# Queries and keys of an attention layer projected two heads to a lane, and side pieces of a scan pipeline at new places

**Trace summary.** One profiled execution on the slowest core, in us unless ns is written; L12 is line 12 of the kernel. 1 busy time (PEld: TensorE's weight loads), 2 busy tenths in 40 slices (PEclk: granted clock), 3 DMA queues, 4 the chain that ended last, 5 costly groups with the idle time before them and its releaser, 6 DMA issues.

```text
span 3552.5 us, 64204 instructions
## 1 busy us (share of the span) xinstructions
PE 3160.0 (89%) x22014; PEld 2619.3 (74%) x22014; DVE 2692.7 (76%) x3450; ACT 2872.2 (81%) x6599; POOL 2672.8 (75%) x3086
## 2 busy tenths in 40 slices
PE   7578788999999999999999999999999999997875
PEld 3466677778787878788787878787887878785653
DVE  0476788879797978889797979788897979792631
ACT  1577978899998989898999989899889989883522
POOL 0396988979797888889797978888897988890500
PEclk8798999999999999999999999999999999997966
DMA  4122222212122221222121222222221212220100
GB/s 167 47 64 68 73 74 72 81 62 83 61 81 64 79 68 59 78 69 83 61 83 64 81 62 76 71 65 78 64 85 59 84 61 73 66 71 14 42 0 8
DMA packets 131907, 240.02 MB, mean 68 GB/s; under 512 B 15007, under 2 KB 30495, under 8 KB 131184
## 3 DMA queue, kind: packets, MB, share of 16 engines
q1 hardware_dynamic: 131584, 235.92, 21.5%
HBM read 230.78 MB, written 5.08 MB: 66 GB/s over the span
## 4 chain that ended last, share of the span: by engine, by line
PE 45%; ACT 28%; DVE 13%; POOL 6%; issue 5%; DMA 0%; POOLq 0%; DVEq 0%; ACTq 0%; SPq 0%
ACT decay L681 11%; PE ps_b L615 9%; PE ps_y L643 9%; DVE hst L720 6%; ACT dbut L691 5%; PE ps_v L819 4%; PE ps_x L819 4%; POOL g L735 4%; PE ps_x L825 4%; PE ps_x L1307 3%; PE ps_x L1332 3%; PE ps_v L825 2%; POOL dbut L700 2%; PE ps_v L870 2%; ACT L776 1%
## 5 line engine op out<-in xcount | busy, mean ns | idle before, releaser
L735 POOL TENSOR_TENSOR g<-hst,c_bc 128x512 f32<-128x512 f32 x1536 | 1973.2, 1285 | 480.2 <-PE ps_y L643 389.8
L720 DVE TENSOR_TENSOR_SCAN hst<-decay,ps_b 128x512 f32<-128x512 f32 x1536 | 1829.2, 1211 | 407.8 <-PE ps_b L615 248.1
L681 ACT ACTIVATE decay<-delta,acoef 128x256 f32<-128x256 f32 x3072 | 1379.1, 499 | 29.9 <-DVE hst L720 29.3
L615 PE MATMUL ps_b<-ident,dbut 128*128 128x128 f32 x6144 | 944.2, 277 | 136.6 <-POOL dbut L700 65.7
L643 PE MATMUL ps_y<-ident,g 128*128 128x128 f32 x6144 | 943.7, 277 | 22.1 <-ACT u L1026 18.4
L700 POOL TENSOR_SCALAR dbut<-dut,bcm 128x256 f32<-128x256 f32 x1536 | 772.8, 503 | 200.0 <-ACT dut L927 200.0
L615 PEld LDWEIGHTS ps_b<-ident,dbut 128*128 128x128 f32 x6144 | 707.1, 142 | 208.1 <-issue 110.2
L643 PEld LDWEIGHTS ps_y<-ident,g 128*128 128x128 f32 x6144 | 734.3, 142 | 145.1 <-issue 50.4
L691 ACT ACTIVATE dbut<-dut,bcm 128x256 f32<-128x256 f32 x1536 | 767.1, 500 | 12.7 <-PE ps_b L615 10.0
L1387 ACT ACTIVATE pT<-ps_x 128x1024 f32<-128x1024 f32 x128 | 129.9, 1015 | 71.6 <-PE ps_x L1342 70.2
L1332 PE MATMUL ps_x<-qT,kT 18*128 18x256 f32 x1024 | 158.2, 429 | 19.6 <-ACT pT L1387 17.2
(11 more groups left out here) (194 smaller groups left out, 3752.5 us busy)
## 6 DMA issues: line engine op xcount, KB each, us to landing
c_bc<-c_rows SPq DMA_DIRECT2D x768, 256.0 KB, 3.2
ada_w<-in_ada_w_dram SPq DMA_DIRECT2D x1, 5120.0 KB
weights<-in_weights_dram SPq DMA_DIRECT2D x1, 4832.0 KB, 35.5
x<-in_x_dram SPq DMA_DIRECT2D x16, 256.0 KB, 2.7
rows_bc<-mod_rows SPq DMA_DIRECT2D x16, 256.0 KB, 3.4
gate<-mod_rows SPq DMA_DIRECT2D x32, 128.0 KB, 3.8
out_dram<-x SPq DMA_DIRECT2D x16, 256.0 KB, 3.6
wc<-in_wc_dram SPq DMA_DIRECT2D x1, 2048.0 KB, 20.8
```

Source lines behind the costliest of these rows:

```text
L615: last = nc.tensor.matmul(ps_b[:, u % 2, e * T + t * P:e * T + (t + 1) * P], dbut[:, u % NDBU, t, e * P:(e + 1) * P], ident[:, :], is_tran ...
L681: last = nc.scalar.activation(decay[:, u % (DA_AHEAD + 2), e, :], delta[s][:, eb, :], ACT.Exp, scale=acoef[:, s, eb, n:n + 1])
L720: nc.vector.tensor_tensor_scan(line(hst[:, u % NHST, :, :].rearrange("p e t -> p (e t)")), line(decay[:, u % (DA_AHEAD + 2), :, :].rearran ...
L735: nc.gpsimd.tensor_tensor(g[:, u % NG, :, :], hst[:, u % NHST, :, :], c_bc[:, k % NCB * CHUNK + n % CHUNK, :].unsqueeze(1) .broadcast_to([ ...
```

**Starting point.**

- time, median of 3 runs: 3549.85 us (3549.77 to 3554.39)
- the profiled execution's own time: 3554.28 us
- its span in the profile: 3552.5 us
- TensorE busy: 3160.0 us, 89%
- ScalarE busy: 2872.2 us, 81%
- VectorE busy: 2692.7 us, 76%
- GpSimd busy: 2672.8 us, 75%
- mean granted TensorE clock: 0.951 of full speed

**Computes.**

```python
def _L2_cond_ref(x, emb, src_mask, ...):
    xn = layer_norm(x, norm_w, norm_b)
    q = (xn @ q_w + q_b).reshape(B, T, 16, 16)
    k = (xn @ k_w + k_b).reshape(B, T, 16, 16)
    att = jnp.einsum('bnhl,bmhl->bnmh', q, k)
    att = att + (1.0 - src_mask.reshape(B, 1, T, 1)) * -1000000.0
    att = jax.nn.softmax(att, axis=2)
    v = ((xn @ v_w + v_b) * src_mask[:, :, None]).reshape(B, T, 16, 16)
    y = jnp.einsum('bnmh,bmhl->bnhl', att, v).reshape(B, T, 256)
    ...
    return x + h
```

**Change tried.** The weights of queries and keys are packed without padding: a block of 128 rows holds eight heads, two to a lane of 32. ScalarE writes each query block twice, times a column (lanes2) that is one for the channels of one of the two heads and zero for the other's; VectorE does the same with the keys. The rows that carry mask and maximum stand in the half of the lane that is zero. The mask row, with the key bias, is kept in four blocks (keyrows), filled by four transfers instead of one. The scores contract over 32 rows instead of 17 and 18. The numbers in all thirteen stages of PLACES change (two stages are shown); SPECIAL holds the old numbers for the turns -1 to 1 and 14 to 18, with the l2a lists shortened by the pieces that are gone, so that the new ones hold in turns 2 to 13.

```diff
-               wq2=(DB, 4 * P), wk2=(DB, 4 * P), wv2=(DB, D), wo2=(DB, D),
+               wq2=(DB, D), wk2=(DB, D), wv2=(DB, D), wo2=(DB, D),
...
     "l2a": {
-        "PE": (49, 50, 51, 52, 53, 53, 54, 55, 58, 59, 59, 61, 63, 67, 70, 72, 75, 81, 84, 89, 95),
-        "ACT": (47, 49, 53, 53, 61),
-        "DVE": (46, 49, 55, 61, 63, 65, 70, 72, 74, 81, 83, 88, 95, 97),
-        "SP": (-32, 63),
+        "PE": (49, 50, 51, 54, 55, 57, 59, 61, 63, 66, 70, 72, 76, 85, 89, 91, 95),
+        "ACT": (46, 49, 57, 61),
+        "DVE": (46, 48, 58, 60, 63, 64, 70, 72, 74, 84, 89, 91, 95, 97),
+        "SP": (-18, 64),
     },
     "l2b": {
-        "PE": (2, 4, 11, 13, 13, 19, 19, 24, 24, 28, 30, 31, 34, 34, 35, 38, 39, 40, 42),
-        "ACT": (3, 14, 17, 23, 27, 27, 32, 36, 39, 40),
-        "DVE": (31, 42),
+        "PE": (4, 7, 12, 13, 15, 19, 21, 22, 22, 26, 32, 32, 34, 34, 36, 36, 38, 39, 39),
+        "ACT": (7, 14, 20, 23, 25, 26, 32, 35, 38, 39),
+        "DVE": (29, 40),
     },
...
+                    for hb in range(4):
+                        nc.scalar.activation(keyrows[:, hb, :], keyrows[:, hb, :], ACT.Identity,
+                                             bias=c["bk2"][:, hb:hb + 1]).then_inc(S["keys_made"], 1)
...
-            sp.dma_start(keymask[DH2:P:LANE, :], mask_rows[0, b, :].partition_broadcast(P // LANE)).then_inc(S["key_in"], 16)
+            for hb in range(4):
+                sp.dma_start(keyrows[KEY_AT[hb % 2]:P:LANE, hb, :],
+                             mask_rows[0, b, :].partition_broadcast(P // LANE)).then_inc(S["key_in"], 16)
...
-            for k in range(4):
+            for k in range(2):
                 yield next(at)
                 if k == 0:
                     pe.wait_ge(S["xt_sb_c"], nth("xt_sb_c", b, 1))
-                if k >= 2:
-                    pe.wait_ge(S["q_sb"], nth("q_sb", b, k - 1))
                 for j in range(2):
-                    last = project(bank(ps_x, (1, 0, 1, 0)[k], 2)[:, j, :], (w["wq2"], w["wk2"])[k // 2],
-                                   (2 * (k % 2) + j) * P, P, xt_x, DB)
+                    last = project(bank(ps_x, 1 - k, 2)[:, j, :], (w["wq2"], w["wk2"])[k], j * P, P, xt_x, DB)
...
-                        last = nc.tensor.matmul(bank(ps_x, j, TB)[:, q, :], qT[r:r + DH2 + 1, hb, q * P:(q + 1) * P],
-                                                kT[r:r + DH2 + 1, hb, :], start=True, stop=True)
+                        last = nc.tensor.matmul(bank(ps_x, j, TB)[:, q, :], qT[r:r + LANE, hb, q * P:(q + 1) * P],
+                                                kT[r:r + LANE, hb, :], start=True, stop=True)
...
-                        last = nc.tensor.matmul(bank(ps_x, j % 2, 2)[:, j // 2, :], kT[r:r + DH2 + 2, hb, m * P:(m + 1) * P],
-                                                qT[r:r + DH2 + 2, hb, :], start=True, stop=True)
+                        last = nc.tensor.matmul(bank(ps_x, j % 2, 2)[:, j // 2, :], kT[r:r + LANE, hb, m * P:(m + 1) * P],
+                                                qT[r:r + LANE, hb, :], start=True, stop=True)
...
-            for k in range(2):
-                yield next(at)
-                act.wait_ge(S["qk_full"], nth("qk_full", b, k + 1))
-                for j in range(2):
-                    hb = 2 * k + j
-                    last = nc.scalar.activation(qT[:, hb, :], bank(ps_x, 1 - k, 2)[:, j, :], ACT.Identity,
-                                                bias=c["bq2"][:, hb:hb + 1])
-                last.then_inc(S["q_sb"], 1)
+            yield next(at)
+            act.wait_ge(S["qk_full"], nth("qk_full", b, 1))
+            for hb in range(4):
+                last = nc.scalar.activation(qT[:, hb, :], bank(ps_x, 1, 2)[:, hb // 2, :], ACT.Identity,
+                                            scale=c["lanes2"][:, hb % 2:hb % 2 + 1], bias=c["bq2"][:, hb:hb + 1])
+            last.then_inc(S["q_sb"], 1)
...
-                    nc.vector.scalar_tensor_tensor(out=kT[:, hb, :], in0=bank(ps_x, 1 - k, 2)[:, j, :],
-                                                   scalar=c["bk2"][:, hb:hb + 1], in1=keymask[:, :], op0=ALU.add,
+                    nc.vector.scalar_tensor_tensor(out=kT[:, hb, :], in0=bank(ps_x, 0, 2)[:, k, :],
+                                                   scalar=c["lanes2"][:, j:j + 1], in1=keyrows[:, hb, :], op0=ALU.mult,
                                                    op1=ALU.add).then_inc(S["k_sb"], 1)
```

More of the change, by code:

```diff
@@ L58 @@
 LANE = 32
+KEY_AT = (DH2, 0)
 PERIOD = 96
@@ L99 @@
     "l0_in": {
[L100 to L103, removed]
+        "PE": (12, 15, 23, 28, 29, 34, 36, 41, 42, 42),
+        "ACT": (5, 11, 15, 27, 31, 40, 42),
+        "DVE": (-1, 8, 11),
+        "SP": (-9, 38),
     },
     "prep0": {
[L106 to L109, removed]
+        "PE": (46, 47, 49, 53, 60, 69, 70, 74),
@@ L110 @@
+        "ACT": (48, 52, 55, 56, 59, 64, 64, 64, 68, 69, 70, 74),
+        "DVE": (59, 66, 67),
+        "SP": (58, 303),
     },
     "prep1": {
[L112 to L115, removed]
+        "PE": (46, 48, 64, 67, 78, 92, 94, 96),
+        "ACT": (63, 67, 72, 73, 76, 80, 80, 80, 93, 94, 94, 95),
+        "DVE": (78, 82, 87),
+        "SP": (97, 131),
     },
     "l0_mx": {
-        "PE": (85, 86, 90, 91, 96),
@@ L119 @@
-        "ACT": (88, 93, 114),
+        "PE": (88, 90, 92, 93, 96),
+        "ACT": (92, 94, 145),
     },
     "l0_post": {
-        "PE": (43, 46, 74, 76, 79, 82, 82, 84),
-        "DVE": (45, 76, 84),
+        "PE": (43, 46, 75, 76, 80, 82, 83, 86),
+        "DVE": (46, 76, 85),
     },
     "l1_post": {
[L126 to L129, removed]
+        "PE": (1, 2, 3, 4, 6, 6, 8, 9, 12),
+        "ACT": (8,),
+        "DVE": (2, 3, 11),
@@ L130 @@
+        "SP": (-15, 155),
     },
     "l1_in": {
-        "PE": (6, 6, 10, 10, 16, 17, 22, 22, 25, 26, 28),
-        "ACT": (6, 9, 13, 18, 23, 28),
-        "DVE": (5, 7, 11, 13, 13, 15, 16, 19, 20, 21, 22),
+        "PE": (6, 8, 10, 10, 16, 17, 25, 27, 28, 28, 31),
+        "ACT": (2, 11, 12, 20, 29, 31),
+        "DVE": (-2, 6, 6, 13, 14, 15, 16, 21, 23, 23, 25),
     },
     "prep2": {
-        "PE": (28, 31, 32, 34, 38, 43, 45, 46),
-        "ACT": (32, 32, 37, 37, 37, 40, 40, 41, 44, 44, 44, 45),
@@ L139 @@
[L139 to L140 removed]
+        "PE": (31, 32, 33, 34, 37, 43, 44, 46),
+        "ACT": (32, 33, 35, 36, 36, 40, 40, 41, 44, 44, 44, 45),
+        "DVE": (38, 42, 43),
+        "SP": (52, 125),
     },
     "l2a": {
[L143 to L146 removed]
+        "PE": (49, 50, 51, 54, 55, 57, 59, 61, 63, 66, 70, 72, 76, 85, 89, 91, 95),
@@ L152 @@
     },
     "l2_tail": {
-        "PE": (43, 43, 43, 44),
-        "ACT": (42, 43),
-        "DVE": (42, 43, 45),
+        "PE": (43, 44, 44, 45),
+        "ACT": (42, 44),
+        "DVE": (42, 43, 46),
     },
     "l3": {
[L159 to L162, removed]
+        "PE": (53, 54, 54, 55, 55, 64, 66, 68, 71, 72, 74),
+        "ACT": (46, 53, 59, 62, 68, 70, 72, 79),
@@ L163 @@
+        "DVE": (46, 49, 55, 57, 66, 73, 74, 76, 77, 83, 93),
+        "SP": (15, 61, 91, 318),
     },
     "l3_tail": {
-        "PE": (84, 87, 89, 90),
-        "ACT": (87,),
+        "PE": (85, 86, 87, 99),
+        "ACT": (86,),
     },
@@ L171 @@
 SPECIAL = {
+    -1: {
+        "l0_in": {
+            "PE": (11, 14, 21, 26, 26, 30, 30, 41, 42, 42),
+            "ACT": (4, 9, 15, 24, 30, 37, 42),
+            "DVE": (-1, 8, 10),
+            "SP": (-15, 31),
+        },
+        "prep0": {
+            "PE": (46, 48, 49, 50, 56, 69, 72, 73),
+            "ACT": (48, 49, 55, 56, 56, 61, 62, 62, 70, 71, 71, 73),
+            "DVE": (56, 64, 66),
+            "SP": (50, 299),
+        },
+        "prep1": {
+            "PE": (46, 48, 63, 64, 78, 88, 92, 96),
+            "ACT": (58, 64, 72, 72, 75, 79, 80, 80, 89, 90, 92, 96),
+            "DVE": (78, 83, 86),
+            "SP": (84, 106),
+        },
+        "l0_mx": {
+            "PE": (85, 86, 90, 91, 96),
+            "ACT": (88, 93, 114),
+        },
+    },
@@ new lines @@
+    0: {
+        "l0_in": {
+            "PE": (11, 14, 21, 26, 26, 30, 30, 41, 42, 42),
+            "ACT": (4, 9, 15, 24, 30, 37, 42),
+            "DVE": (-1, 8, 10),
+            "SP": (-15, 31),
+        },
+        "prep0": {
+            "PE": (46, 48, 49, 50, 56, 69, 72, 73),
+            "ACT": (48, 49, 55, 56, 56, 61, 62, 62, 70, 71, 71, 73),
+            "DVE": (56, 64, 66),
+            "SP": (50, 298),
+        },
+        "prep1": {
+            "PE": (46, 48, 63, 64, 78, 88, 92, 96),
+            "ACT": (58, 64, 72, 72, 75, 79, 80, 80, 89, 90, 92, 96),
+            "DVE": (78, 83, 86),
+            "SP": (84, 106),
+        },
+        "l0_mx": {
+            "PE": (85, 86, 90, 91, 96),
+            "ACT": (88, 93, 114),
+        },
+        "l0_post": {
+            "PE": (43, 46, 74, 76, 79, 82, 82, 84),
+            "DVE": (45, 76, 84),
+        },
+    },
@@ new lines @@
+    1: {
+        "l0_in": {
```

(281 more changed lines are left out.)

22 lines of the change are left out of this document (12 added, 10 removed).

**Outcome.** Faster: a run takes 3.0% less time than it did.

The kernel takes 3445.45 us (median of 4 runs, 3439.72 to 3448.54) where it took 3549.81 us: a ratio of 0.9702, 95% interval 0.9685 to 0.9719. The profiled execution took 3439.72 us, its span is 3438.0 us. It is the fastest of the four, and the profiled one of the kernel before is the slowest of its four (3554.28 us), so that the two traces lie 10 us further apart than the medians.

The account below looks back on a forecast made before the run. The prediction took TensorE, the fullest engine, and its order as the bound: 3549.9 us less 51 us (three quarters of 67.6 us removed work), new places at zero, gives 3499 us, 3476 to 3532 us in 8 of 10 cases.

Parts of the forecast that it names:

- the new places set at zero with 20 us either way: New places of side pieces in the twelve middle turns: could spread or bunch the pieces, counted as 0, 20 us either way.
- TensorE's scan waits on GpSimd and VectorE: TensorE's scan transposes wait for GpSimd's and VectorE's results, 65.7 and 52.5 us; a shorter TensorE meets those waits more often.
- TensorE is the fullest engine and its order the backbone: Steady turn: TensorE busy 194.7 and 195.9 us in two 207 us stretches, 45% of the chain; its order sets the turn.
- 67.6 us of TensorE's work removed: Query and key projections, 512 matmuls, 135.3 us busy: two heads in a lane halve them, 67.6 us less, 4.2 a turn.
- nothing else is removed: Whole kernel: apart from the halved query and key projections, the change takes no work away.
- The three further mask transfers of a turn: Mask transfers added in each turn: small and off the chain, no time counted.
- Three quarters of the removed work, 51 us, arrive: Of the 67.6 us taken off TensorE, 51 us shorten the kernel, as waits and ScalarE's 187 us are met more often.
- Scores over 32 rows cost nothing: Score matmuls: 32 rows instead of 17 or 18 but as many columns, so nothing added.
- ScalarE still writes four query blocks: ScalarE's query copies after the projection: still four blocks, as VectorE still writes four key blocks.
- The way to slower: New places bunch TensorE's pieces ahead of scans; ps_b waits of 248.1 us grow 35%, 87 us; slower by over 0.2%: 0.08.
- The 3570 us forecast for that case: Kernel time predicted if bunched pieces lengthen the scan's ps_b waits by 87 us and eat the gain: about 3570 us.

**Why the prediction was wrong.**

**What the time went to.** The new places of the side pieces brought about as much as the removed work, and the prediction had them at nothing. With the work of the change put back (each query and key projection issued twice, all else as after) the kernel took 3501.5 us. So of the 104.4 us the removed projection work is worth 56 us, and the rest, above all the new places, 48 us. With the padded projections themselves at the new places it took 3511.5 us, 38 us less than before; there TensorE waited 10.7 us for ScalarE's query copies, a hand-over that the change removes. With the unpadded projection at the old places it took 3516.9 us; from there the new places bring 71 us, 52 us of them from the lists of a turn's first half (3465.0 us with those alone), where no query or key is projected. A turn has 96 scan units, its first half is units 0 to 47.

**Step that failed: the new places set at zero with 20 us either way.** They bring 38 to 48 us with the projection work kept, and 71 us on top of the unpadded projection. The trace of before had the sign on show: in each steady turn TensorE stood still for 2.0, 1.5, 1.3 and 1.2 us at four hand-overs, waiting for ScalarE, 66.4 us in eleven turns, always at the same pieces in units 24 to 41. After, 18.4 us of them are left. With the unpadded projection at the old places, and with only the second half's lists new, they stayed at 66.4 us; with only the first half's lists new 18.6 us were left: those places removed them. The prediction read only TensorE's scan waits on GpSimd and VectorE, 65.7 and 52.5 us over the span, and did not ask what else its idle time was.

**The clock, which the prediction did not weigh.** In the trace of before TensorE's granted clock fell to 1.2 GHz ten times in eleven turns, each time right behind a stretch with one or more of these hand-overs. The falls cost about 16.8 us, an estimate from the first halves of the turns: 103.9 us with two falls, 102.3 us with one, 100.6 us with none. It fell six times with the unpadded projection at the old places, fourteen times with only the second half's lists new, and never in these turns with only the first half's lists new, with all places new, or with the work put back. So of the 50.5 us by which the kernel with the work put back was shorter than before in these turns, about a third came through the clock. Why it falls in some turns and not in others is not known.

**TensorE is the fullest engine and its order the backbone: right, and more so after.** Its share of the chain rose from 45% to 56%. At the new places its work counts one for one: the doubled projections added 37.6 us of busy time to eleven turns and 37.3 us to their length.

**67.6 us of TensorE's work removed: right in size.** The projections went from 135.3 to 70.0 us busy, 65.3 us. That nothing else is removed was not quite so: the hand-over of the query copies went too. The three further mask transfers of a turn stayed off the chain, in which DMA has 0% before and after.

**Three quarters of the removed work, 51 us, arrive: right only at the new places.** There it is 56 us. With the unpadded projection at the old places it is 33 us, half: 13.7 us of what TensorE saved in eleven turns came back as longer waits, the mechanism for which the quarter was taken off, but larger.

**Scores over 32 rows cost nothing: right.** A matmul of them has a median of 374 ns before and after, and the two groups have 147.8 and 158.4 us busy after, 151.2 and 158.2 us before. The Trainium skill's page "TensorE: Matmul & The Clock Gate", in the table of "Why this matters for your kernels", says that a single matmul over 32 rows takes the time of one over 128; the trace agrees for 17, 18 and 32 rows.

**ScalarE still writes four query blocks: right in count, not in price.** The four copies now carry a scale column besides the bias, and their median rose from 466 to 553 ns; 64 of them cost ScalarE 5.6 us more. No run separates what they cost in time.

**The way to slower, places that bunch TensorE's pieces so that the scan's 248.1 us of waits on ps_b grow, did not happen in the change:** they fell to 143.0 us. (The 3570 us forecast for that case take the full 67.6 us off; with the 51 us of the forecast the same rise gives 3586 us.) That new places can cost time is shown by one mix of lists: with the stages of layers 0 and 1 in the first half put back and layer 2's left new, the kernel took 3619.0 us, 70 us more than before. There the scan's waits on ps_b were 221.7 us, less than before, so it was not by that path.

**What stays open.** Which pair of pieces in the first half carries the 52 us was not separated. The parts are not independent: with the unpadded projection the second half's lists alone shorten their own units by 21.0 us in eleven turns and lengthen units 0 to 47, which stand at their old places, by 20.0 us, of which some 15 us are not the clock; that kernel took 3522.6 us.

**What to carry to other kernels.**

In a stream that every engine works in a fixed order, look through the fullest engine's waits for those that come once in every turn at the same piece and with the same length: they can come from the order, and then new places take them away without any work removed. Look also at the granted clock behind such stretches, as the wait can cost a second time there. Work taken off the fullest engine is worth its busy time only where other waits do not take up the slack; measure it by putting the work back into the new kernel, not only by trying it in the old one. Places belong together: a list that is good with its neighbours can be worse than both alternatives when half of it is changed.

**What the runs showed of the hardware.**

A ScalarE copy of 128x256 from PSUM with a bias column took 466 ns, and with a scale and a bias column 553 ns. The two groups, before (min/median/max ns):

```profile
L1370 ACT ACTIVATE qT<-ps_x,columns x64: 453/466/475, 571.6 to 3418.7; 128x256 f32<-128x256 f32 x64
```

After:

```profile
L1685 ACT ACTIVATE qT<-ps_x,columns x64: 544/553/569, 568.2 to 3308.9; 128x256 f32<-128x256 f32 x64
```

The 87 ns for one more column were not expected. The Trainium skill's page "ScalarE: Activation LUTs", in "What ACT_TABLE_LOAD costs", says that each per-partition pointer operand of an activation adds about 93 ns; the trace agrees within 6 ns. On VectorE the keys' step, which multiplies by a column where it added one, kept its time: 475 ns before, 473 ns after.
